# A decoder layer on one core: products of the identity in TensorE's waits of the last two rounds and between the two parts

## The chip, the cores and the metric

The kernel runs on one core of one Trainium2 chip. The metric is the device time of one execution in microseconds (us); of several runs the median is taken. Engines are named as in the profile: PE is TensorE (its weight loads stand apart as PEld), DVE is VectorE, ACT is ScalarE, POOL is GpSimd, SP is SyncE. The granted clock of PE has two levels here, 0.50 and 1.00 in the profile, which are 1.2 and 2.4 GHz.

## What is computed

One decoder layer in float32 on x of shape (8, 256, 256): a causal linear attention with normalised flows, a cross attention on a context of 256 rows, and a mixture of 8 experts with the best two for each row, each followed by a layer norm on the sum with its input.

```python
x = _layernorm(x + flow_attention_causal(x, Wq, bq, Wk, bk, Wv, bv, Wo, bo))
x = _layernorm(x + cross_attention(x, ctx_512, ...))
logits = x @ Ws + bs
topk_w, topk_idx = top_k(logits, 2)
h = silu(x @ Wg[e]) * (x @ Wu[e])
x = _layernorm(x + sum over the two experts of softmax(topk_w) * (h @ Wd[e]))
```

## The kernel before

The program has two parts, each a block in which every engine has its own instruction stream; a block ends with a barrier over all engines (line L386 in the profile).

The first part is a software pipeline over the 8 sequences: in round b, sequence b goes through the flow attention, sequence b - 1 through the cross attention, and sequence b - 2 through the end of the cross attention and the routing (`LAG = 2`), so there are 10 rounds, 0 to 9. Each engine has a function `round_of(b, lags)` that writes out by hand the order in which the pieces of the up to three sequences stand; rounds 3 to 7 run in a loop on the engine. Round 8 holds only the sequences 7 (cross attention) and 6 (routing), round 9 only the routing of sequence 7. On PE the pieces that matter here are, for a round b:

- `cross_out` (transposes of ox), `cross_project` (14 products at L1101 and L1102), `cross_kv`, `flow_project`: the projections.
- `cross_x` (transposes of x1, which DVE and POOL have normed), then `cross_q` and the k and v products, then `cross_stack` (8 pieces, each copied out by ACT).
- `cross_plain` (L1307, 8 pieces): scores, of which DVE takes the maximum (smax, L909); piece n + 2 waits for the maximum of piece n.
- `route_x` (transposes of x2) and `route_logits` (L1380), fp32 products with 48 columns.
- `cross_max` (L1314): transposes of neg_max; ACT copies them and moves them by DMA into xqS, for which the first `cross_score` waits.
- `cross_score` (L1325, 8 pieces) and `cross_mix` (L1336): scores again, ACT's exponentials (probs, L631) between them.
- `route_ranks` (L1389): fp32 products of the chosen experts with a triangle or with ones. DVE makes the row numbers from them (row_of, pos), and POOL scatters the rows of x2 into slots_x by indirect DMA (L504). The first part ends when these have landed.

PE's products on fp32r operands (the identity as identr among them) and on plain fp32 operands (the identity as ident) both occur.

In the second part DVE first makes the plan of the tiles (plan, 39 tiles of 128 rows); SP then loads the rows of tile 0 (xg), and PE begins with their transposes (L1836), the gate and up products (L1844, 344 columns) and the down products (L1880). After the last tile POOL gathers the rows back, and DVE adds and norms them.

PE's stream in the second part begins with one wait:

```python
            @block.tensor
            def _(pe):
                mm = nc.tensor.matmul
                pe.wait_ge(plan_ready, 1)
```

The banks of PSUM are named bank[0] to bank[7]; bank[0] to bank[3] lie in low_ps. In rounds 8 and 9 the flow attention has ended, and bank[0] holds nothing that is read; in the second part bank[0] takes the transposes of xg.

Of the kernel before, what the change touches and what calls it, by code (L numbers as in the profile page):

```python
# [23 lines left out]
P = 128  # L24
B, L, D = 8, 256, 256
H, DH = 16, 16
COPIES = 6
NI = L // P
# [23 lines left out]
def decoder_layer(nc, x, ctx_512, L0_attn_Wq, L0_attn_bq, L0_attn_Wk, L0_attn_bk, L0_attn_Wv, L0_attn_bv,  # L52
# [10 lines left out]
    with ExitStack() as stack:  # L63
# [322 lines left out]
        with nc.Block() as block:  # L386
# [704 lines left out]
            def _(pe):  # L1091
# [55 lines left out]

                def flow_x(b):
                    pe.wait_ge(x_loaded, count(b, 16, 16))
                    if is_first(b):  # L1150
                        pe.wait_ge(const_step, 2)
                    else:
                        pe.wait_ge(o_ready, count(b, NI, 0))
                    transposes(bank[0], x_in, NK).then_inc(xT_ps, 1)
# [238 lines left out]
                def round_of(b, lags):  # L1393
# [3 lines left out]
                    if 2 in lags:  # L1397
                        cross_out(b - 2)
                    if 1 in lags:
                        cross_kv(b - 1, 0)  # L1400
                        flow_project(b - 1)
                    if 2 in lags:
                        cross_project(b - 2)
                    if 0 in lags:
                        flow_qkv(b, 0)
# [21 lines left out]
                    if 1 in lags:  # L1427
                        cross_stack(b - 1, 6)
                        cross_stack(b - 1, 7)
                        cross_plain(b - 1, 0)  # L1430
                        cross_plain(b - 1, 1)
                    if 0 in lags:
                        flow_stack(b, 2)
                    if 1 in lags:
                        cross_plain(b - 1, 2)
                    if 0 in lags:
                        flow_stack(b, 3)
                    if 1 in lags:
                        cross_plain(b - 1, 3)
                    if 0 in lags:  # L1440
                        flow_stack(b, 4)
                    if 1 in lags:
                        cross_plain(b - 1, 4)
                    if 0 in lags:
                        flow_stack(b, 5)
                    if 1 in lags:
                        cross_plain(b - 1, 5)
                    if 0 in lags:
                        flow_stack(b, 6)
                    if 1 in lags:  # L1450
                        cross_plain(b - 1, 6)
                    if 2 in lags:
                        route_x(b - 2)
                    if 0 in lags:
                        flow_stack(b, 7)
                    if 1 in lags:
                        cross_plain(b - 1, 7)
                    if 2 in lags:
                        route_logits(b - 2)
                    if 1 in lags:  # L1460
                        cross_max(b - 1)
                    if 0 in lags:
                        flow_cumulate_weighted(b)
                    if 1 in lags:
                        cross_score(b - 1, 0)
                    if 2 in lags:
                        route_ranks(b - 2)
                    if 1 in lags:
                        cross_score(b - 1, 1)
                    if 0 in lags:  # L1470
                        flow_score(b, 0)
                    if 1 in lags:
                        cross_score(b - 1, 2)
                        cross_mix(b - 1, 0)
                    if 0 in lags:
                        flow_score(b, 1)
                    if 1 in lags:
                        cross_score(b - 1, 3)
                    if 0 in lags:
                        flow_cumulate_sources(b)  # L1480
                        flow_score(b, 2)
                    if 1 in lags:
                        cross_score(b - 1, 4)
                        cross_mix(b - 1, 1)
# [3 lines left out]
                    if 1 in lags:  # L1488
                        cross_score(b - 1, 5)
                    if 0 in lags:  # L1490
                        flow_score(b, 4)
                        flow_apply(b, 1)
                    if 1 in lags:
                        cross_score(b - 1, 6)
                    if 0 in lags:
# [5 lines left out]
                    if 1 in lags:  # L1501
                        cross_score(b - 1, 7)
                    if 0 in lags:
                        flow_apply(b, 2)
                        flow_score(b, 7)
                    if 1 in lags:
                        cross_mix(b - 1, 3)
                    if 0 in lags:
# [43 lines left out]
        with nc.Block() as block:  # L1552
# [275 lines left out]
            def _(pe):  # L1828
                mm = nc.tensor.matmul
                pe.wait_ge(plan_ready, 1)  # L1830
# [105 lines left out]
```

## Time and profile before

| what | value |
|---|---|
| median of 3 runs | 920.12 us (918.54 to 920.72) |
| profiled execution, its own time | 918.31 us |
| its span, first to last instruction | 916.5 us |
| mean granted clock of PE | 0.887 |
| PE busy | 725.1 us, 79% of the span, 5646 records |
| PEld busy | 623.7 us, 68% |
| DVE busy | 548.3 us, 60% |
| ACT busy | 319.0 us, 35% |
| POOL busy | 234.0 us, 26% |

The span is cut from one execution, whose own time is 1.8 us above the span. The shares are means over stages with different limits; what a change in one stage is worth is read from that stage. PE's matmul records overlap, since a matmul's end is later than the start of the next; so the pace of a run of products is read from the distance of their starts, not from the length of a record. In the rows of the timeline several equal instructions in a row are merged (x4), with the time from the first one's start to the last one's end; idle time of the engine before them and what ended it stand in brackets.

### The profile page before, as it was taken

The numbers are of one execution on the slowest core, as the hardware profiler recorded it, in microseconds if no ns is written. First come the engines' busy times: TensorE is split into PE (matmuls) and PEld (weight loads), VectorE is DVE, ScalarE is ACT, GpSimd is POOL, SyncE is SP. The second block draws the span as 40 slices with busy tenths as digits, with TensorE's granted clock in tenths as the row PEclk, the third lists the DMA queues.
The fourth block names the chain that finished last, engine by engine and source line by source line (L and its number), as shares of the span: only waits on it lengthen the run. The fifth ranks groups of instructions, "written<-read, shape, count | busy, mean of one in ns | idle before, by whom it ended". The sixth has DMA issues, their size and how long they took to land. (4 is left out here: it accounts for less than half of the span.)

```text
span 916.5 us, 16961 instructions
## 1 busy us (share of the span) xinstructions
PE 725.1 (79%) x5646; PEld 623.7 (68%) x5647; DVE 548.3 (60%) x1074; ACT 319.0 (35%) x564; POOL 234.0 (26%) x204
## 2 busy tenths in 40 slices
PE   1688798989989989899898652599999999999200
PEld 1657576676776766867767431599999999999200
DVE  4546669678586695786875512544544544545365
ACT  3315444554364444544543231122222222223000
POOL 5001001111011101110111012779968000000484
PEclk9859999998997997999888585699999999999755
DMA  7970000001000000000000000365531111111263
GB/s 240 408 293 13 1 7 25 29 13 37 6 23 24 6 24 25 15 35 6 11 24 1 17 19 35 116 220 186 172 127 40 40 34 40 40 34 35 86 176 116
DMA packets 39503, 64.16 MB, mean 70 GB/s; under 512 B 4640, under 2 KB 24752, under 8 KB 39472
## 3 DMA queue, kind: packets, MB, share of 16 engines
q1 hardware_dynamic: 31024, 36.22, 11.5%
q0 software_dynamic: 7040, 25.30, 8.3%
q10 hardware_dynamic: 1408, 2.23, 0.7%
q8 instruction: 19, 0.31, 0.1%
q14 instruction: 12, 0.10, 0.0%
HBM read 33.33 MB, written 30.28 MB: 69 GB/s over the span
## 5 line engine op out<-in xcount | busy, mean ns | idle before, releaser
L1759 DVE SCALAR_TENSOR_TENSOR gated<-tanh_g,gate_ps 128x688 f32<-128x688 f32 x39 | 34.0, 871 | 89.6 <-ACT tanh_g L1671 89.5
L844 DVE TENSOR_TENSOR masked<-low_ps,mask 128x768 f32<-128x768 f32 x64 | 61.1, 955 | 40.7 <-PE low_ps L1218 40.7
L504 POOL DMA_INDIRECT slots_x<-x,pos x32 | 32.0, 1000 | 191.4 <-DVE pos L999 184.1
L1671 ACT ACTIVATE tanh_g<-gate_ps 128x688 f32<-128x688 f32 x39 | 29.1, 746 | 145.4 <-PE gate_ps L1844 145.4
L1610 POOL DMA_INDIRECT back<-slots_y,back_row x32 | 31.1, 972 | 158.8 <-DMA slots_y<-yg 151.0
L1587 POOL TENSOR_TENSOR expert_lo<-raw_expert,expert_hi 128x2752 fp32r<-128x2752 f32 (+1 forms) x14 | 67.1, 4808 | 0.0
L485 POOL TENSOR_TENSOR rstd<-vare,minus_half 128x2 f32<-128x2 f32 x8 | 5.7, 717 | 233.1 <-DVE vare L871 233.1
L631 ACT ACTIVATE probs<-gate_ps 128x512 f32<-128x512 f32 x64 | 38.3, 598 | 72.1 <-PE up_ps L1325 63.9
L1880 PE MATMUL low_ps<-expert_hi,hiddenT_hi 128*128 x234 | 60.8, 296 | 1.1 <-ACT hiddenT_hi L1675 1.1
L1880 PE MATMUL low_ps<-expert_lo,hiddenT_hi 128*128 x234 | 57.6, 283 | 0.0
L1844 PE MATMUL gate_ps<-expert_hi,xgT_hi 128*128 x156 | 51.7, 332 | 2.7 <-ACT xgT_hi L1667 1.3
L1844 PE MATMUL up_ps<-expert_hi,xgT_hi 128*128 x156 | 53.3, 342 | 0.0
L1844 PE MATMUL gate_ps<-expert_lo,xgT_hi 128*128 x156 | 51.0, 327 | 0.0
L1844 PE MATMUL gate_ps<-expert_hi,xgT_lo 128*128 x156 | 50.4, 323 | 0.0
L1844 PE MATMUL up_ps<-expert_hi,xgT_lo 128*128 x156 | 50.2, 322 | 0.0
L1844 PE MATMUL up_ps<-expert_lo,xgT_hi 128*128 x156 | 50.0, 320 | 0.0
L1880 PEld LDWEIGHTS low_ps<-expert_hi,hiddenT_hi 128*128 128x128 f32 x234 | 44.3, 189 | 1.5 <-issue 1.5
L1325 PE MATMUL gate_ps<-xqS,xkS 64*128 64x256 f32 x128 | 35.4, 362 | 12.1 <-ACT probs L631 8.5
L1880 PEld LDWEIGHTS low_ps<-expert_lo,hiddenT_hi 128*128 128x128 f32 x234 | 44.6, 191 | 0.0
L1779 DVE COPY yg<-low_ps 128x256 f32<-128x256 f32 x39 | 16.6, 425 | 44.8 <-PE low_ps L1880 44.8
L909 DVE TENSOR_REDUCE smax<-gate_ps 128x4 f32<-128x1024 f32 x32 | 38.9, 1215 | 5.9 <-PE gate_ps L1307 5.9
L909 DVE TENSOR_REDUCE smax<-up_ps 128x4 f32<-128x1024 f32 x32 | 38.9, 1217 | 2.3 <-PE up_ps L1307 2.3
(315 smaller groups left out, 2178.0 us busy)
## 6 DMA issues: line engine op xcount, KB each, us to landing
slots_x<-zeros SPq DMA_DIRECT2D x8, 2048.0 KB, 19.4
raw_expert<-in_L_ffn_Wg_dram POOLq DMA_DIRECT2D x8, 688.0 KB, 4.9
raw_expert<-in_L_ffn_Wu_dram POOLq DMA_DIRECT2D x8, 688.0 KB, 5.8
raw_expert<-in_L_ffn_Wd_dram POOLq DMA_DIRECT2D x8, 640.0 KB, 7.0
xg<-slots_x SPq DMA_DIRECT2D x39, 128.0 KB, 2.0
slots_y<-yg SPq DMA_DIRECT2D x39, 128.0 KB, 1.7
x_in<-in_x_dram SPq DMA_DIRECT2D x8, 256.0 KB, 2.7
x_dram<-x ACTq DMA_DIRECT2D x8, 256.0 KB, 2.0
```

The lines of the kernel that those rows point to most:

```text
L504: nc.gpsimd.indirect_dma_start(out=slots_x, out_offset=bass.IndirectOffsetOnAxis(ap=pos[:, i, k:k + 1], axis=0), in_=x2[:, i, :], in_offse ...
L631: nc.scalar.activation(probs[:, h % PROBS].rearrange("p i l -> p (i l)"), bank[4 + 2 * (h % 2)][:], ACT.Exp, scale=QK_SCALE).then_inc(prob ...
L844: V.tensor_tensor(masked[:, 2 * p % MASKED:2 * p % MASKED + 2].rearrange("p r m l -> p r (m l)"), low_ps[:, 2:4, 0:3 * P], mask3[:].rearra ...
L909: V.tensor_reduce(smax[:, :, :, n].rearrange("p i r -> p r i"), (gate_ps, up_ps)[n % 2][:].rearrange("p r (i l) -> p r i l", i=NI), AX.X, ...
L1325: last = mm(bank[4 + 2 * r][:, j * L:(j + 1) * L], xkS[head_rows(r), p, cols(j)], xqS[head_rows(r), p, :], start=True, stop=True)
L1587: nc.gpsimd.tensor_tensor(expert_lo[:, slot, part], w[:, part], expert_hi[:, slot, part].bitcast(F32), ALU.subtract).then_inc(expert_ready, 1)
L1610: nc.gpsimd.indirect_dma_start(out=back[k][r][:], out_offset=None, in_=slots_y, in_offset=bass.IndirectOffsetOnAxis(ap=back_row[:, t, k:k ...
L1671: nc.scalar.activation(tanh_g[:], gate_ps[:, :, 0:HF], ACT.Tanh, scale=0.5).then_inc(tanh_g_ready, 1)
L1759: V.scalar_tensor_tensor(out=gated[:], in0=tanh_g[:], scalar=1.0, in1=gate_ps[:, :, 0:HF], op0=ALU.add, op1=ALU.mult).then_inc(gated_ready, 1)
L1779: V.tensor_copy(yg[r][:], bank[3][:, 0:D]).then_inc(y_ready, 1)
L1844: ins = mm(psum[:, half, 0:HF], t[:, k, :], part[:, bass.ds(slot, 1), w + k * F + half * HF:w + k * F + (half + 1) * HF] .rearrange("p e f ...
L1880: ins = mm(bank[3][:, 0:D], t_part[:, t, :], part[:, bass.ds(slot, 1), WD + t * D:WD + (t + 1) * D].rearrange("p e d -> p (e d)"), start=( ...
```

## The change

A function `stream(b, n)` on PE issues n products of the fp32r identity with itself (128 stationary columns, 256 moving columns) into bank[0], in the rounds 8 and 9 alone (`b >= B`, and b a number, not the loop's register). It is called at 22 places of `round_of`. In the second part PE issues 96 products of the fp32 identity with 64 of its columns ahead of its wait for the plan, also into bank[0]. Nothing reads these results, and no wait is added or taken away.

```diff
+GAP_STREAMS = 96
...
+                def stream(b, n):
+
+                    if isinstance(b, int) and b >= B:
+                        for _ in range(n):
+                            mm(bank[0][:, 0:2 * P].rearrange("p (n t) -> p n t", n=2), identr[:],
+                               identr[:].unsqueeze(1).to_broadcast([P, 2, P]), start=True, stop=True)
+
...
                     if 2 in lags:
                         cross_out(b - 2)
+                        stream(b, 6)
                     if 1 in lags:
                         cross_kv(b - 1, 0)
                         flow_project(b - 1)
                     if 2 in lags:
                         cross_project(b - 2)
+                        stream(b, 20)
...
                         cross_plain(b - 1, 0)
+                        stream(b, 3)
                         cross_plain(b - 1, 1)
+                        stream(b, 3)
...
                     if 2 in lags:
                         route_x(b - 2)
+                        stream(b, 4)
                     if 0 in lags:
                         flow_stack(b, 7)
                     if 1 in lags:
                         cross_plain(b - 1, 7)
+                        stream(b, 3)
                     if 2 in lags:
                         route_logits(b - 2)
+                        stream(b, 20)
                     if 1 in lags:
                         cross_max(b - 1)
+                        stream(b, 12)
                     if 0 in lags:
                         flow_cumulate_weighted(b)
                     if 1 in lags:
                         cross_score(b - 1, 0)
+                        stream(b, 2)
                     if 2 in lags:
                         route_ranks(b - 2)
                     if 1 in lags:
                         cross_score(b - 1, 1)
+                        stream(b, 2)
...
                     if 1 in lags:
                         cross_mix(b - 1, 3)
+                        stream(b, 4)
...
             @block.tensor
             def _(pe):
                 mm = nc.tensor.matmul
+                for _ in range(GAP_STREAMS):
+                    mm(bank[0][:, 0:P // 2], ident[:], ident[:, 0:P // 2], start=True, stop=True)
                 pe.wait_ge(plan_ready, 1)
```

Left out are the same lines again: `stream(b, 3)` behind each further cross_plain and `stream(b, 2)` behind each further cross_score.

PE in round 8, from the last plain scores (xkS, xqS) to the first shifted ones (xqS, xkS), before:

```order
L1114 MATMUL low_ps<-ident,x_139 128x128 x4
L1307 MATMUL up_ps<-xkS,xqS 128x256 x4
L1380 MATMUL low_ps<-router_w,x2T 128x48 x4
L1314 MATMUL gate_ps<-ident,neg_max 16x128 x2
L1325 MATMUL gate_ps<-xqS,xkS 128x256
```

The same place in the change:

```order
L1115 MATMUL low_ps<-ident,x_139 128x128 x4
L1153 MATMUL low_ps<-identr 128x256 x4
L1315 MATMUL up_ps<-xkS,xqS 128x256 x4
L1153 MATMUL low_ps<-identr 128x256 x3
L1388 MATMUL low_ps<-router_w,x2T 128x48 x4
L1153 MATMUL low_ps<-identr 128x256 x20
L1322 MATMUL gate_ps<-ident,neg_max 16x128 x2
L1153 MATMUL low_ps<-identr 128x256 x12
L1333 MATMUL gate_ps<-xqS,xkS 128x256
```

Nothing changed places; 27 products of the identity stand between the transposes of x2 and those of neg_max, and twelve behind them.

PE at the end of round 9 and the start of the second part, before:

```order
L1380 MATMUL low_ps<-router_w,x2T 128x48 x4
L1389 MATMUL low_ps<-chosen,tri_strict 128x48
L1389 MATMUL low_ps<-chosen,ones 128x48
L1389 MATMUL low_ps<-chosen,tri_strict 128x48
L1389 MATMUL low_ps<-chosen,ones 128x48 x2
L386 UNCONDITIONAL_BRANCH
L1827 UNCONDITIONAL_BRANCH
L1836 MATMUL low_ps<-ident,xg_187 128x128 x2
```

The same place in the change:

```order
L1388 MATMUL low_ps<-router_w,x2T 128x48 x4
L1153 MATMUL low_ps<-identr 128x256 x20
L1397 MATMUL low_ps<-chosen,tri_strict 128x48
L1397 MATMUL low_ps<-chosen,ones 128x48
L1397 MATMUL low_ps<-chosen,tri_strict 128x48
L1397 MATMUL low_ps<-chosen,ones 128x48 x2
L387 UNCONDITIONAL_BRANCH
L1857 UNCONDITIONAL_BRANCH
L1861 MATMUL low_ps<-ident 128x64 x96
L1868 MATMUL low_ps<-ident,xg_187 128x128 x2
```

The 96 products stand behind the branch that ends the first part and ahead of the transposes of tile 0.

## Rows read from the trace of the kernel before

**Rows 1.** Stretches: us from start, length, busy us (records) per engine, granted clock, DMA share, GB/s

```profile
570.00:581.00 11.00, 0.26 (x2) 0.29 (x2) 9.39 (x22) 3.86 (x2) 4.51 (x11) 0.50 0.60 204
...
590.00:855.00 265.00, 263.65 (x1922) 261.13 (x1922) 130.56 (x198) 70.02 (x114) 103.45 (x50) 1.00 0.25 84
```

**Rows 2.** Events of line L386, the end of the first part's block

```profile
L386 PEldq EVENT_SEMAPHORE  x1: 51/51/51, 570.0 to 570.0; - x1
```

**Rows 3.** Timeline between the parts: start, us, engine, line, what, [idle before <- releaser]

```profile
559.40 0.17 DVE L999 CAST pos<-pos_f 128x4 int32<-128x4 f32 x1
...
580.74 0.66 PE L1836 MATMUL low_ps<-ident,xg 128*128 128x128 f32 x2 [22.29 <-DMA xg<-slots_x]
```

**Rows 4.** Line L1389, the ranks: shortest, median, longest ns, first and last start

```profile
L1389 PEld LDWEIGHTS low_ps<-chosen,ones x48: 192/192/333, 160.4 to 558.0; 128*128 128x128 f32 x48
L1389 PE MATMUL low_ps<-chosen,ones x48: 275/275/413, 160.5 to 558.0; 128*128 128x48 f32 x48
```

**Rows 5.** Timeline, fp32 products with 48 columns, lower clock

```profile
514.72 1.94 PE L1380 MATMUL low_ps<-router_w,x2T 128*128 128x48 f32 x8
...
556.54 0.63 PE L1389 MATMUL low_ps<-chosen,ones 128*128 128x48 f32 x2
...
557.39 1.05 PE L1389 MATMUL low_ps<-chosen,ones 128*128 128x48 f32 x4
```

**Rows 6.** Timeline, fp32 products with 48 and 16 columns, upper clock

```profile
465.98 0.39 PE L1389 MATMUL low_ps<-chosen,ones 128*128 128x48 f32 x2
...
466.43 0.61 PE L1389 MATMUL low_ps<-chosen,ones 128*128 128x48 f32 x4
...
471.58 0.37 PE L1203 MATMUL low_ps<-econs,ones 128*128 128x16 f32 x2
471.80 0.38 PE L1203 MATMUL low_ps<-econs,tri 128*128 128x16 f32 x2
```

**Rows 7.** Stretches of 5 us in rounds 7 and 8

```profile
455.00:460.00 5.00, 5.00 (x25) 4.27 (x25) 3.15 (x3) 1.76 (x3) 0.00 (x0) 0.50 0.14 52
...
500.00:505.00 5.00, 4.88 (x36) 4.44 (x35) 1.34 (x3) 3.88 (x9) 0.00 (x0) 0.86 0.00 0
```

**Rows 8.** Timeline, fp32r products with 256 columns, upper and lower clock

```profile
487.22 0.29 PE L1101 MATMUL up_ps<-xattn_kv_hi,cT_lo 128*128 128x256 f32 x1
487.34 0.28 PE L1102 MATMUL up_ps<-bias_rows,onesr 128*128 128x256 f32 x1
...
496.27 0.42 PE L1101 MATMUL up_ps<-xattn_q_hi,x1T_lo 128*128 128x256 f32 x1
496.49 0.41 PE L1101 MATMUL up_ps<-xattn_q_hi,x1T_hi 128*128 128x256 f32 x1
```

**Rows 9.** Timeline of PE in round 8

```profile
493.60 0.66 PE L1114 MATMUL gate_ps<-ident,x 128*128 128x128 f32 x4 [2.04 <-DVE x L888]
...
513.98 0.80 PE L1307 MATMUL up_ps<-xkS,xqS 64*128 64x256 f32 x4
...
516.46 0.63 PE L1314 MATMUL gate_ps<-ident,neg_max 128*16 128x128 f32 x2
520.16 0.58 PE L1325 MATMUL gate_ps<-xqS,xkS 64*128 64x256 f32 x1 [3.08 <-DMA xqS<-neg_maxT]
```

**Rows 10.** Timeline, the seventh and eighth pair of scores of round 8

```profile
533.06 0.38 PE L1325 MATMUL gate_ps<-xqS,xkS 64*128 64x256 f32 x1 [1.17 <-ACT probs L631]
...
534.73 0.38 PE L1325 MATMUL gate_ps<-xqS,xkS 64*128 64x256 f32 x1 [0.17 <-ACT probs L631]
```

**Rows 11.** Timeline of PE in round 9

```profile
542.37 0.55 PE L1101 MATMUL up_ps<-xattn_out_hi,x1T_hi 128*128 128x256 f32 x1 [1.49 <-DVE x1T_lo L763]
...
549.39 1.12 PE L1114 MATMUL low_ps<-ident,x 128*128 128x128 f32 x4 [3.70 <-DVE x L946]
...
556.08 0.66 PE L1389 MATMUL low_ps<-chosen,tri_strict 128*128 128x48 f32 x2 [2.95 <-DVE chosen L980]
```

**Rows 12.** Timeline, first products of the second part

```profile
582.97 0.49 PE L1844 MATMUL gate_ps<-expert_lo,xgT_hi 128*128 x1
...
586.12 0.49 PE L1844 MATMUL up_ps<-expert_hi,xgT_hi 128*128 x1
```

More of the change, by code:

```diff
@@ L1439, in round_of @@
                         cross_plain(b - 1, 3)
+                        stream(b, 3)
                     if 0 in lags:
@@ L1443, in round_of @@
                         cross_plain(b - 1, 4)
+                        stream(b, 3)
                     if 0 in lags:
@@ L1447, in round_of @@
                         cross_plain(b - 1, 5)
+                        stream(b, 3)
                     if 0 in lags:
@@ L1451, in round_of @@
                         cross_plain(b - 1, 6)
+                        stream(b, 3)
                     if 2 in lags:
                         route_x(b - 2)
+                        stream(b, 4)
                     if 0 in lags:
@@ L1457, in round_of @@
                         cross_plain(b - 1, 7)
+                        stream(b, 3)
                     if 2 in lags:
                         route_logits(b - 2)
+                        stream(b, 20)
                     if 1 in lags:
                         cross_max(b - 1)
+                        stream(b, 12)
                     if 0 in lags:
@@ L1473, in round_of @@
                         cross_score(b - 1, 2)
+                        stream(b, 2)
                         cross_mix(b - 1, 0)
@@ L1478, in round_of @@
                         cross_score(b - 1, 3)
+                        stream(b, 2)
                     if 0 in lags:
@@ L1483, in round_of @@
                         cross_score(b - 1, 4)
+                        stream(b, 2)
                         cross_mix(b - 1, 1)
@@ L1489, in round_of @@
                         cross_score(b - 1, 5)
+                        stream(b, 2)
                     if 0 in lags:
@@ L1494, in round_of @@
                         cross_score(b - 1, 6)
+                        stream(b, 2)
                     if 0 in lags:
@@ L1502, in round_of @@
                         cross_score(b - 1, 7)
+                        stream(b, 2)
                     if 0 in lags:
```

## The prediction, made before the result was known

> **What bounds the kernel now.** I read the table of stretches first. From 590 to 855 us, in the second part, PE is busy 263.65 of 265.00 us at a granted clock of 1.00; the other engines are far below that, so this stretch lasts as long as PE's products last, and whatever moves its start moves the end of the kernel by as much. In the stretch before it, 570 to 581 us, PE does two records and the granted clock is 0.50, which is 1.2 GHz of the two levels 1.2 and 2.4 [rows 1]. The list of events of the line that closes the first part shows why nothing can be done earlier: PE passes the barrier between the parts at 570.0 us [rows 2]. The timeline then shows that the barrier hangs on a chain: the last row numbers (pos) are cast at 559.40, POOL scatters by them, and PE's first work of the second part, the transposes of tile 0, starts at 580.74, having waited 22.29 us for the load of xg [rows 3]. So PE has from 570.0 to 580.74, that is 10.7 us, that cost nothing if filled, and every us beyond is paid at the end. In the last two rounds (some 486 to 558 us) the chain goes through PE and back through DVE, ACT and DMAs, and PE's products there run partly at the lower level; what is saved on PE in that chain moves pos, and from pos to the barrier (10.6 us) all is of fixed length.
>
> **The gap between the parts: the large term.** GAP_STREAMS puts 96 products ahead of PE's wait for the plan, behind the barrier. Operands are plain fp32, 128 stationary columns and 64 moving ones. What does one cost? The existing fp32 products of the ranks show it: the kernel has 3 of them with ones in each of 8 rounds, 24, and the trace has 48 loads and 48 products for them, so one fp32 product is two records, each with its own load [rows 4]; two in a row on the same stationary tile are loaded again. At the lower clock the records start (557.39 - 556.54) / 4 = 0.213 us apart with 48 columns [rows 5]. At the upper one (466.43 - 465.98) / 4 = 0.112 us with 48 columns, and (471.80 - 471.58) / 2 = 0.11 us with 16 columns [rows 6]. A third of the columns costs the same, so it is the load of 128 columns that sets the pace, and 64 columns should cost what 48 do. The gap is then 96 x 2 = 192 records: 192 x 0.213 = 40.9 us at the lower level, 192 x 0.112 = 21.5 us at the upper. As the upper bound I take the row of logits, 8 records in 1.94 us, less the last one's own 0.41: 1.53 / 7 = 0.22, or 42.2 us [rows 4, 5]; the lower bound is 0.056 us a record, at which they would just fit the wait.
>
> Which level? After the barrier PE has stood still for over 11 us at 0.50 [rows 1]. The row nearest to such products is the stretch 455 to 460 us: PE is busy 5.00 of 5.00 us, with loads for 4.27, doing short products and transposes between many loads, and the granted clock stays at 0.50 all through [rows 7]. The gap's products are of that kind, more load than product. I therefore take the lower level throughout: 40.9 us, so tile 0 starts 40.9 - 10.7 = **30.2 us late**, and since PE is the bound from there on, all of it reaches the end. What is queued behind them on PE is the whole second part; ACT, DVE, POOL and SP are ready earlier and wait for it.
>
> The Trainium skill, "TensorE: Matmul & The Clock Gate", section "LDWEIGHTS (loading the stationary operand)", prices a load at its columns divided by 1.2, an estimated 107 ns for 128. By it the 192 records would take an estimated 20.5 us at either level, end 9.8 late and give some 925 us; the trace agrees at the upper level (0.11) and not at the lower (0.213, measured twice over), the row decides, and this gets no chance of its own.
>
> **The last two rounds: the small term.** A product of stream() is fp32r with 256 columns. Such products start 0.12 us apart at the upper level and 0.22 at the lower [rows 8], and they stand where the diff calls stream(): 106 in round 8, 50 in round 9. Along the chain:
> 1. Six ahead of the k product cost 6 x 0.12 = 0.7 us at once; twenty more (2.4 us) go into a wait of 2.04 us before the transposes of x1 at 493.60 [rows 9] (2.2 us from the start of a next product): those start 0.9 late.
> 2. The 14 products of q follow; at the upper level they save 14 x (0.22 - 0.12) = 1.4, less 0.9: 0.5 early. The eight copies of the stacks on ACT hide most of what the stacks save; I take 0.3 more, less rounding: 0.7 early at the first plain score.
> 3. The maxima on DVE set the pace of the plain scores, and three products (0.36 us) fit beside them. But from the last plain score at 513.98 to the transposes of neg_max at 516.46 there are 2.48 us now [rows 9]; with the score at the upper level (0.36), three products (0.36), logits (8 x 0.112 = 0.9) and twenty products (2.4) it is 4.0. The last plain score comes 0.9 early, so the transposes come 0.6 late.
> 4. The wait for the DMA of neg_maxT, 3.08 us before the first score at 520.16 [rows 9], covers twelve products (1.4). The transposes gain 0.3: score 0 is 0.3 to 0.4 late.
> 5. From score 0 at 520.16 to score 7 at 534.73 there are 14.57 us for seven steps; at the upper level a step is 534.73 - 533.06 = 1.67 us, so 11.7 [rows 9, 10]. Two products in each lie beside the exponentials, and I charge 0.3 for the steps with a mix: 2.6 gained, 2.2 early in sum.
> 6. The projection of round 9 (14 products from 542.37 on) would gain 1.4; before it PE waits 1.49 us for DVE [rows 11] and has little to do, so I take half, 0.7.
> 7. In round 9 the transposes of x2 gain 0.5, the logits 1.0, the ranks 1.1 (half taken, 0.5). Twenty products fit the 3.70 us before the transposes and twenty the 2.95 before the ranks [rows 11]. That is 2.0.
>
> Sum: 2.2 + 0.7 + 2.0 = **4.9 us early** at the barrier. Bounds: 7 us if nothing stands in the way of the chain, and 1 us late if the twenties run at the lower level (2 us more at each of three places). If PE's waits are filled, what is late next is DVE (maxima, norms) and ACT (exponentials), which no step here touches.
>
> **Sum.** -4.9 + 30.2 = +25.3. The profiled execution took 918.31 us (span 916.5), which gives 943.6; the median of the runs shown, 920.12, is 1.8 above it, and against it I forecast **945.4 us**. This case's own range is 941 to 952 (gap 40.9 to 42.2, rounds -7 to +1, a little for the phase in which the first tile of the second part finds the clock).
>
> **Rivals.**
> A. The gap's products lift the clock. Take it that they run low for as long as the second part's first products do now: some 13 of these, 0.29 us apart ((586.12 - 582.97) / 11 [rows 12]), 3.8 us. Then 18 records go at 0.213 (3.8 us) and 174 at 0.112 (19.5): 23.3 us, 12.6 late. The first tile then starts at the upper level, where its 13 products are half as far apart, and gives back 1.9. 920.1 - 4.9 + 12.6 - 1.9 = **925.9**. For it: PE is busy without a pause. Against it: the stretch of [rows 7], busy without a pause and low.
> The Trainium skill states this rival as the rule (same page, "Part 1: The HAM clock gate", "What's actually happening"): the throttled state is the default, and activity releases it. By that rule the time is A's; [rows 7] speak against it for this kind of activity.
> B. Faster: the products fit the wait. This needs 10.7 us for 96, 0.112 us each, and so one record for a product, or no reload of the identity. Then they end at 570.0 + 10.8, nothing is late, and tile 0 starts at the upper level: 920.1 - 4.9 + 0.1 - 1.9 = **913.4**. It decides where a record costs 0.056 us or less; no row shows under 0.11, and [rows 4] show two records each. For it speaks only that 96 x 0.112 meets the wait so well.
> C. The change doesn't do in the rounds what it says: the clock stays low there. Then twenty products are 4.4 us: the transposes of neg_max come 5 late, the ranks 1.4, x2 0.7, x1 0.9, and the plain scores about 2. 920.1 + 30.2 + 10 = **960**. Against it: from 496.27 on products of the same kind run back to back [rows 8], and from 500 to 505 us the granted clock is 0.86 in the mean [rows 7].
>
> **How the numbers follow.** Forecast 0.72, A 0.15, B 0.07, C 0.04, no change that can be told 0.02. About 0.2% (1.8 us) is what a measurement here can tell from no change. B alone is faster: 0.07; same 0.02; slower 0.91. The range must take in A to leave out no more than 2 in 10: 924 to 952 holds A with some room on either side and the forecast's own range.
>
> **What would show it.** In the changed kernel's timeline: 192 records of the identity in the gap, 0.213 us apart, from 565 to 606, the granted clock 0.50 there, and tile 0's transposes 41 us behind the barrier rather than 10.7. The barrier itself near 565 rather than 570.0, scores 1.67 us apart from the first on, the transposes of neg_max later behind the last plain score than now. Wrong would be: a granted clock of 1.00 in the gap (A), one record per product or a start of tile 0 by 11 us behind the barrier (B), a barrier at 570 or later (C).

## The result and the profile after

| | before | after |
|---|---|---|
| median of 4 runs | 919.33 us (917.95 to 920.72) | 943.0 us (935.47 to 946.65) |
| ratio, 95% interval | | 1.0247 [1.0181, 1.0313] |
| profiled execution, span | 918.31, 916.5 us | 944.18, 942.4 us |
| mean granted clock of PE | 0.887 | 0.893 |
| PE busy, records | 725.1 us, 5646 | 776.0 us, 5994 |

The change makes the kernel 2.5% slower. The 348 further records are the 156 products of `stream` and the 192 of the gap. In code after the change a line number is higher by 1 to 32, so that L386 is L387 and L1836 is L1868.

First the end of the first part, from the events of the line with the barrier, to be held against [rows 2]:

```profile
L387 PEldq EVENT_SEMAPHORE  x1: 51/51/51, 567.6 to 567.6; - x1
```

Then PE's timeline between the parts, the one that answers to [rows 3] and [rows 12]:

```profile
567.72 41.19 PE L1861 MATMUL low_ps<-ident 128*128 128x64 f32 x192 [11.68 <-PEq L387]
608.71 0.64 PE L1868 MATMUL low_ps<-ident,xg 128*128 128x128 f32 x2
...
610.90 0.49 PE L1876 MATMUL gate_ps<-expert_lo,xgT_hi 128*128 x1
...
613.77 0.49 PE L1876 MATMUL gate_ps<-expert_hi,xgT_lo 128*128 x1
```

And the stretches (us from start, length, busy us and records of PE, PEld, DVE, ACT and POOL, granted clock, DMA share, GB/s), of which the one from 576 us on answers to [rows 1] and the one at 500 us to [rows 7]:

```profile
500.00:505.00 5.00, 3.93 (x32) 3.78 (x32) 1.05 (x3) 4.02 (x9) 0.58 (x1) 1.00 0.00 0
522.00:528.80 6.80, 6.35 (x37) 4.11 (x36) 1.69 (x11) 2.82 (x7) 2.60 (x3) 0.50 0.11 39
529.00:536.00 7.00, 5.35 (x56) 3.10 (x56) 0.00 (x0) 4.83 (x9) 1.14 (x2) 1.00 0.11 40
576.00:607.00 31.00, 31.00 (x148) 31.00 (x147) 3.19 (x2) 0.00 (x0) 26.18 (x15) 0.50 0.44 155
615.00:880.00 265.00, 262.61 (x1924) 260.75 (x1923) 132.61 (x201) 70.41 (x116) 79.22 (x36) 1.00 0.21 68
```

The barrier is passed at 567.6 us, 2.4 earlier than before (in this trace the transposes of ox in round 8 start 0.16 later, at 486.65 and not 486.49). Then 192 records run without a pause, 41.0 us from the first one's start to tile 0's transposes, 0.2135 us each, at a granted clock of 0.50 throughout: in the stretch from 576 us on PE and its loads are both busy 31.00 of 31.00 us. Tile 0 starts at 608.71 and not at 580.74, 28.0 us late. From there on the kernel is the one before: PE busy for 262.61 of 265.00 us at 1.00. From tile 0 to the end it takes 942.4 - 608.7 = 333.7 us, where before it was 916.5 - 580.7 = 335.8, so 2.1 of the 28.0 are given back. The page's groups by cost have the products as a line of their own, with the wait ahead of them, which is the barrier:

```profile
L1861 PE MATMUL low_ps<-ident 128*128 128x64 f32 x192 | 41.2, 421 | 11.7 <-PEq L387 11.7
```

Last PE's timeline in the two rounds, for [rows 9 to 11]:

```profile
494.51 0.60 PE L1115 MATMUL gate_ps<-ident,x 128*128 128x128 f32 x4
...
513.32 0.50 PE L1315 MATMUL up_ps<-xkS,xqS 64*128 64x256 f32 x4
...
515.02 2.62 PE L1153 MATMUL low_ps<-identr 128*128 128x256 f32 x20
517.49 0.38 PE L1322 MATMUL gate_ps<-ident,neg_max 128*16 128x128 f32 x2
...
520.94 0.38 PE L1333 MATMUL gate_ps<-xqS,xkS 64*128 64x256 f32 x1 [1.65 <-DMA xqS<-neg_maxT]
...
523.60 0.58 PE L1333 MATMUL gate_ps<-xqS,xkS 64*128 64x256 f32 x1
...
528.88 0.38 PE L1333 MATMUL gate_ps<-xqS,xkS 64*128 64x256 f32 x1
...
530.55 0.38 PE L1333 MATMUL gate_ps<-xqS,xkS 64*128 64x256 f32 x1 [0.74 <-ACT probs L632]
...
531.42 1.07 PE L1344 MATMUL gate_ps<-probs,xv 128*32 128x256 f32 x16
532.42 0.38 PE L1333 MATMUL gate_ps<-xqS,xkS 64*128 64x256 f32 x1
...
534.26 0.38 PE L1333 MATMUL gate_ps<-xqS,xkS 64*128 64x256 f32 x1 [0.91 <-ACT probs L632]
...
536.12 0.38 PE L1333 MATMUL gate_ps<-xqS,xkS 64*128 64x256 f32 x1
...
543.76 0.36 PE L1102 MATMUL up_ps<-xattn_out_hi,x1T_hi 128*128 128x256 f32 x1 [0.78 <-DVE x1T_lo L764]
...
545.38 0.28 PE L1103 MATMUL up_ps<-bias_rows,onesr 128*128 128x256 f32 x1
...
554.73 0.42 PE L1397 MATMUL low_ps<-chosen,tri_strict 128*128 128x48 f32 x2 [0.49 <-DVE chosen L981]
```

The twenty products at 515.02 end behind the maxima: the transposes of neg_max start 4.17 us behind the last plain score and not 2.48. The scores begin at 520.94 and the eighth pair stands at 536.12, so that seven steps take 15.18 us, more than the 14.57 of before: from 522 to 528.8 us the granted clock is 0.50, and a record of a score is 0.58 long at 523.60 and 0.38 from 528.88 on. Behind them everything is at the upper level, and the ranks start 1.35 us earlier than before.

The runs of one kernel spread more than the runs before the change had shown, from which the prediction took 0.2% for what can be told: on the chips of the experiments the kernel before took 906 to 925 us, and the runs of most of the others lie 13 us or more apart. Below, medians are therefore given with the number of runs, and the reasons are read from distances inside a trace. The ratios leave out runs in a slower state and are not quotients of the medians beside them, which are those of all runs.

### The profile page after: what moved, and what is told of

Read it like the earlier page. It is cut to its first block and busy times, and to the rows that moved or that the text cites. A ratio compares the mean times of both kernels' runs of the same rounds, so it can differ in the third digit from the quotient of the medians.

```text
span 942.4 us, 17657 instructions
## 1 busy us (share of the span) xinstructions
PE 776.0 (82%) x5994; PEld 675.6 (72%) x5995; DVE 548.4 (58%) x1074; ACT 318.7 (34%) x564; POOL 234.2 (25%) x204
## 5 line engine op out<-in xcount | busy, mean ns | idle before, releaser
L1861 PE MATMUL low_ps<-ident 128*128 128x64 f32 x192 | 41.2, 421 | 11.7 <-PEq L387 11.7
L1861 PEld LDWEIGHTS low_ps<-ident 128*128 128x128 f32 x192 | 41.0, 333 | 11.8 <-issue 11.8
L1697 ACT CAST xgT_hi<-low_ps 128x256 fp32r<-128x256 f32 x39 | 14.6, 373 | 87.9 <-PE low_ps L1868 87.9
```

Source lines behind the costliest of these rows:

```text
L1861: mm(bank[0][:, 0:P // 2], ident[:], ident[:, 0:P // 2], start=True, stop=True)
```

## The experiments

The theory after the result: the loss is the gap's 192 records at 0.2135 us against a wait of some 10.7 us; the two rounds gain some 2.5 us, and what is missing of the 4.9 was lost where the clock fell among the scores. The rivals: that products in the gap cost by their mere presence ahead of the plan, or that no choice of operand lifts the clock there; and, for the rounds, that the scores are paced by ACT or by the two products behind each. All kernels compute the whole layer. The times expected for e1_rounds_only, e2_gap_only, e3_gap24 and e4_gap_wide count from a kernel before of some 919 us; on the chip on which these ran it took 915.6, so some 3.7 us have to be taken off them.

Distances in us, each read from one trace; the first columns count from the transposes of ox in round 8 (L1114 before, 486.49 us in the trace before):

| kernel | neg_max | score 0 | score 7 | ranks, round 9 | barrier | barrier to tile 0 | tile 0 to end |
|---|---|---|---|---|---|---|---|
| before | 29.97 | 33.67 | 48.24 | 69.59 | 83.5 | 10.7 | 335.8 |
| after | 30.84 | 34.29 | 49.47 | 68.08 | 80.9 | 41.1 | 333.7 |
| e1_rounds_only | 30.81 | 34.27 | 51.51 | 70.11 | 83.0 | 11.0 | 334.6 |
| e2_gap_only | 30.18 | 33.88 | 50.58 | 71.49 | 85.4 | 41.1 | 333.7 |
| e3_gap24 | 30.82 | 34.27 | 49.29 | 67.89 | 80.8 | 10.5 | 334.4 |
| e4_gap_wide | 30.82 | 34.27 | 49.29 | 67.89 | 80.8 | 11.0 | 332.0 |
| e5_cols128 | 30.82 | 34.28 | 49.47 | 68.08 | 81.0 | 24.2 | 331.8 |
| e6_no20 | 28.70 | 32.16 | 48.20 | 68.23 | 81.1 | 10.6 | 332.0 |
| e7_fill_dma | 28.70 | 32.16 | 44.87 | 63.48 | 76.4 | 10.4 | 332.6 |
| e8_trim | 28.05 | 31.51 | 46.46 | 65.77 | 78.7 | 10.3 | 332.5 |
| e9_best | 28.02 | 31.48 | 45.68 | 64.29 | 77.2 | 10.6 | 331.8 |
| e10_wide_only | 30.20 | 33.90 | 50.60 | 71.52 | 85.5 | 10.2 | 332.6 |

And the times:

| kernel | median (runs) | before on the same chip (runs) | ratio, 95% interval |
|---|---|---|---|
| e1_rounds_only | 913.59 (12) | 915.6 (29) | 0.9949 [0.9909, 0.9989] |
| e2_gap_only | 946.79 (6) | 915.6 (29) | 1.0326 [1.0264, 1.0388] |
| e3_gap24 | 913.13 (12) | 915.6 (29) | 0.9961 [0.9922, 1.0000] |
| e4_gap_wide | 911.47 (12) | 915.6 (29) | 0.9956 [0.9919, 0.9992] |
| e5_cols128 | 923.65 (12) | 915.44 (19) | 1.0057 [1.0014, 1.0101] |
| e6_no20 | 907.96 (6) | 915.44 (19) | 0.9883 [0.9851, 0.9915] |
| e7_fill_dma | 910.8 (8) | 915.44 (19) | 0.9920 [0.9885, 0.9956] |
| e8_trim | 903.13 (6) | 915.44 (19) | 0.9884 [0.9853, 0.9914] |
| e9_best | 905.04 (6) | 917.69 (17) | 0.9864 [0.9819, 0.9909] |
| e10_wide_only | 914.82 (12) | 917.69 (17) | 0.9985 [0.9941, 1.0028] |

**One part at a time.** e1_rounds_only drops the products of the gap:

```diff
-                for _ in range(GAP_STREAMS):
-                    mm(bank[0][:, 0:P // 2], ident[:], ident[:, 0:P // 2], start=True, stop=True)
```

> The change without the 96 products of the gap; the 156 products of rounds 8 and 9 stay. Theory (the loss lies in the gap alone, and the rounds gain what the trace after shows at the barrier, 2.4 us): 917 us, 915 to 918.5, tile 0's transposes 10.7 us behind the barrier. Rival (the products in the rounds stand in the way of the chain and cost as much as they bring): 920 us or more, barrier at 570 or later.

e2_gap_only keeps them and empties `stream`:

```diff
-                    if isinstance(b, int) and b >= B:
+                    if False:
```

> The 96 products of the gap alone, none in the rounds. Theory (192 records 0.213 us apart at the lower clock level, 40.9 us against a wait of 10.7): +30.2 us, 949 us (947 to 951), and the distance from the barrier to tile 0's transposes is 41 us. Rival (the gap costs less by itself, as its products lift the clock in the middle in some executions): 931 to 942, a mean granted clock above that of the kernel before, and a wide spread between executions.

The rounds alone are 0.5% faster; the gap alone is 3.3% slower, and its median stands 31.2 us above that of before. PE's timeline of e2_gap_only at the gap:

```profile
571.48 41.20 PE L1861 MATMUL low_ps<-ident 128*128 128x64 f32 x192 [11.67 <-PEq L387]
612.47 0.63 PE L1868 MATMUL low_ps<-ident,xg 128*128 128x128 f32 x2
```

The 192 records take the same 41.0 us, and tile 0 waits for them as in the change. The whole loss is in the gap. In e1_rounds_only the seven score steps took 17.24 us, more than in any other trace here, as the granted clock was 0.50 for most of them:

```profile
517.10:530.60 13.50, 12.61 (x72) 7.83 (x71) 1.69 (x11) 5.90 (x13) 3.94 (x4) 0.50 0.12 40
```

So products in the rounds do not make sure of the upper level among the scores, though every score has two of them behind it.

**As many as fit.** e3_gap24 issues 24 products in the gap, 48 records:

```diff
-GAP_STREAMS = 96
+GAP_STREAMS = 24
```

> The whole change with 24 products in the gap in place of 96. Theory (only what goes beyond the wait is paid): 48 records x 0.213 = 10.2 us, under 10.7, so tile 0's transposes start 10.7 us behind the barrier and the time is that of the rounds alone, 917 us (915 to 918.5). The clock stays low in the gap, so nothing is gained there. Rival (any product ahead of PE's wait delays the start of the second part, by its loads or its instructions): 920 to 928. Rival A (they lift the clock): tile 0 at the upper level, 2 us less, 913 to 916.

PE's timeline:

```profile
558.11 10.47 PE L1861 MATMUL low_ps<-ident 128*128 128x64 f32 x48 [11.66 <-PEq L387]
568.50 0.66 PE L1868 MATMUL low_ps<-ident,xg 128*128 128x128 f32 x2
...
570.73 0.49 PE L1876 MATMUL gate_ps<-expert_lo,xgT_hi 128*128 x1
571.01 0.49 PE L1876 MATMUL gate_ps<-expert_hi,xgT_lo 128*128 x1
```

48 records in 10.4 us end as xg lands. Tile 0 starts 10.5 us behind the barrier, as before, and the loss is gone. So it is the number of products that costs, not that they stand ahead of the plan. But they bring nothing there either: tile 0's first products are still 0.28 us apart, and what e3_gap24 gains on before, e1_rounds_only gains too.

**Wider products in the gap.** e5_cols128 keeps the 96 products and streams 128 columns, not 64; e4_gap_wide streams 256 columns, 18 times.

```diff
-                    mm(bank[0][:, 0:P // 2], ident[:], ident[:, 0:P // 2], start=True, stop=True)
+                    mm(bank[0][:, 0:P], ident[:], ident[:], start=True, stop=True)
```

> The change with 128 moving columns in place of 64 in its 96 products of the gap: the same 192 records and the same 192 loads, twice the columns. Theory (a load sets the pace whatever the columns, and twice the columns under the same loads lift the clock): the first records 0.213 us apart as before, then 0.112 from where the granted clock goes to 1.00; 22 to 26 us from the barrier to tile 0's transposes, not 41, and tile 0 at the upper level: 10.5 to 14 us slower than the kernel before on the same chip, 926 to 931 where that has 916. Rival (the columns don't matter, the clock stays low behind the barrier): 41 us and 943 to 946. Rival (the columns set the pace): over 0.25 us a record at the lower level.

```diff
-GAP_STREAMS = 96
+GAP_STREAMS = 18
...
-                    mm(bank[0][:, 0:P // 2], ident[:], ident[:, 0:P // 2], start=True, stop=True)
+                    mm(bank[0][:, 0:2 * P].rearrange("p (n t) -> p n t", n=2), ident[:],
+                       ident[:].unsqueeze(1).to_broadcast([P, 2, P]), start=True, stop=True)
```

> The whole change, with 18 products in the gap in place of 96, on the same fp32 identity but with 256 moving columns in place of 64 (two records each, 36 in all). Theory (the 64-column products kept the clock low because they are more load than product; wide ones lift it): some 8 records at 0.47 us, then 28 at 0.215, 9.8 us, which fits the wait; granted clock 1.00 at tile 0, whose products start 0.16 us apart in place of 0.29: 2 us less than the rounds alone, 915 us (913 to 917). Rival (the barrier or plain fp32 keep the clock low whatever the columns): 36 x 0.47 = 16.9 us, tile 0 is 6 us late, 922 to 925.

The stretches and the timeline of e5_cols128 in the gap:

```profile
561.70:567.00 5.30, 5.30 (x25) 5.30 (x26) 4.07 (x13) 3.79 (x2) 3.97 (x10) 0.50 0.44 135
567.20:585.00 17.80, 17.80 (x161) 17.80 (x161) 5.76 (x9) 0.00 (x0) 13.17 (x4) 1.00 0.28 97
```

```profile
561.66 24.29 PE L1861 MATMUL low_ps<-ident 128*128 128x128 f32 x192 [11.67 <-PEq L387]
585.78 0.38 PE L1868 MATMUL low_ps<-ident,xg 128*128 128x128 f32 x2
```

With twice the columns the same 192 records take 24.1 us and not 41.0. The first 25 go at (5.30 / 25) = 0.21 us, as in the change; then the granted clock is 1.00, and 161 take 17.80 us, 0.11 each. The loads are the same in number and size, and both engines are busy all the time in both kernels; only the columns behind each load differ. That is rival A of the prediction, which had put 23.3 us on this and given it to the 64 columns; with 128 it is what happens. It is not a matter of one trace: all twelve runs of e5_cols128, at most 930.56 us, lie below all ten of the change and of e2_gap_only, at least 935.47, if on another chip. By the ratio of 1.0057 it is some 5 us slower than before, and not the 10.5 to 14 expected: against the trace before, its own has 13.5 us more between the barrier and tile 0, but 2.5 less ahead of the barrier and 4.0 less behind the start of tile 0.

e4_gap_wide ends in time and lifts the clock on the way. Its timeline:

```profile
555.51 11.05 PE L1861 MATMUL low_ps<-ident 128*128 128x256 f32 x36 [11.68 <-PEq L387]
566.40 0.38 PE L1869 MATMUL low_ps<-ident,xg 128*128 128x128 f32 x2
...
568.15 0.32 PE L1877 MATMUL gate_ps<-expert_lo,xgT_hi 128*128 x1
568.31 0.32 PE L1877 MATMUL gate_ps<-expert_hi,xgT_lo 128*128 x1
```

Tile 0 starts 11.0 us behind the barrier and its products are 0.16 us apart from the first on. The 36 records took 10.9 us and not the 9.8 expected: from 555.5 to 561.6 us 14 of them, and not 8, ran at 0.50. From tile 0 to the end it takes 332.0 us. The last column of the table of distances divides by this: 331.8 to 332.6 us in the seven kernels with 128 or 256 columns in the gap, whose tile 0 begins at the upper level, and 333.7 to 335.8 in the five others, where it begins at the lower one. In the times it does not show: the ratio of 0.9956 is not told from e3_gap24's 0.9961.

**The twenty behind the logits.** In round 8 they make the transposes of neg_max late. e6_no20 is e4_gap_wide without them:

```diff
-                def stream(b, n):
+                def stream(b, n, last=None):
...
-                        for _ in range(n):
+                        for _ in range(n if last is None or b == B else last):
...
                         route_logits(b - 2)
-                        stream(b, 20)
+                        stream(b, 0, 20)
```

> As the kernel with 18 wide products in the gap, without the twenty products between the logits and the transposes of neg_max in round 8 (round 9 keeps its twenty). Theory (these stand in the way of the chain by 1.0 us or more): the transposes of neg_max 3.0 us behind the last plain score in place of 4.2, and the first score as much earlier; from the transposes of ox in round 8 to the barrier 79.6 us in place of 80.8, some 1 us less in all. Rival (they hold the clock up for the scores): the scores run low for longer, the transposes come earlier but the last score does not, 81 to 83 us to the barrier.

PE's timeline from the last plain score on, and two stretches further on:

```profile
513.89 0.50 PE L1315 MATMUL up_ps<-xkS,xqS 64*128 64x256 f32 x4
...
515.93 0.39 PE L1322 MATMUL gate_ps<-ident,neg_max 128*16 128x128 f32 x2 [0.17 <-DVE neg_max L916]
```

```profile
522.60:532.80 10.20, 9.37 (x56) 5.19 (x56) 0.00 (x0) 4.55 (x9) 3.94 (x4) 0.50 0.15 53
543.10:546.40 3.30, 3.30 (x15) 3.30 (x16) 0.00 (x0) 0.00 (x0) 0.00 (x0) 0.50 0.00 0
```

Both sides came true in part. The transposes of neg_max now start as soon as DVE has the maxima, 2.04 us behind the last plain score and not 4.17, and score 0 is 2.1 us earlier. But the granted clock is 0.50 for 10.2 us among the scores and again in the projection of round 9, the seven steps take 16.04 us, and at the barrier nothing is left: 81.1 us, against 80.8. The ratio of 0.9883 is lower than e4_gap_wide's all the same, but not by this edit as far as the traces tell: from the transposes of ox to the end e6_no20 takes 423.7 us and e4_gap_wide 423.8.

**Products into the DMA's wait.** e7_fill_dma is e6_no20 with 26 products, not 12, behind the transposes of neg_max, where PE waits for their DMA:

```diff
                         cross_max(b - 1)
-                        stream(b, 12)
+                        stream(b, 26)
```

> As the last, and 26 products in place of 12 behind the transposes of neg_max, in the wait for the DMA of neg_maxT (3.3 us from start to start, 26 x 0.118 = 3.1). Theory (the scores of the change ran low because this wait was half empty): granted clock 1.00 through the scores, seven steps of 1.7 to 1.85 us in place of 15.2 in all, 77.5 us from the transposes of ox to the barrier, 2 us less than the last kernel. Rival (the clock falls there all the same, by the small work of the ranks): 15 us for the seven steps and no gain.

The timeline, and the stretch around it:

```profile
522.15 0.39 PE L1322 MATMUL gate_ps<-ident,neg_max 128*16 128x128 f32 x2 [0.17 <-DVE neg_max L916]
522.29 3.35 PE L1153 MATMUL low_ps<-identr 128*128 128x256 f32 x26
525.61 0.38 PE L1333 MATMUL gate_ps<-xqS,xkS 64*128 64x256 f32 x1
...
538.32 0.38 PE L1333 MATMUL gate_ps<-xqS,xkS 64*128 64x256 f32 x1
```

```profile
505.00:559.00 54.00, 44.93 (x367) 35.51 (x365) 23.58 (x76) 17.71 (x34) 6.58 (x7) 1.00 0.06 21
```

The 26 products take 3.35 us and fit: score 0 stands 3.46 us behind the transposes, as it did with twelve. In this execution the granted clock is 1.00 from 505 to 559 us without a break, the seven steps take 538.32 - 525.61 = 12.71 us, and the barrier is 4.7 us nearer than in e6_no20. The times do not show it (medians 910.8 and 907.96). In the two profiled executions, 914.58 and 912.78 us, that is because rounds 0 to 7, the same code in both, ended at 493.45 us in this one and at 487.23 in the other; for the medians the reason is not shown.

**Fewer products.** e8_trim takes from e7_fill_dma the six behind ox in round 8, three of the twenty before x1, one of the gap, and those behind the scores 2 to 7:

```diff
                         cross_out(b - 2)
-                        stream(b, 6)
+                        stream(b, 0, 6)
...
                         cross_project(b - 2)
-                        stream(b, 20)
+                        stream(b, 17, 20)
...
                         cross_score(b - 1, 2)
-                        stream(b, 2)
```

> As the last, and fewer products on the path: none of the six ahead of the k product in round 8, 17 in place of 20 ahead of the transposes of x1, none behind the scores 2 to 7, 17 in the gap. Theory (each of these costs what it takes on the path, 0.9 at x1 and 0.17 at each step of the scores, and the clock holds without them): x1's transposes 7.1 us behind those of ox, as before the change, steps of 1.67 us, 75.7 us to the barrier; 10 us less than the kernel before, 905 where that has 916. Rival (without them the clock falls in the scores or ahead of q): as the last kernel or slower.

```profile
514.30:525.00 10.70, 8.36 (x64) 3.63 (x57) 0.00 (x0) 5.89 (x11) 3.59 (x4) 0.50 0.15 51
```

Of the scores the rival was right: in this stretch among them the granted clock is 0.50, although the wait for the DMA is as full as in e7_fill_dma, and the seven steps take 14.95 us. The 0.7 us gained at x1 stays (neg_max at 28.05). The median is nevertheless the lowest here. In the trace the rounds 0 to 7 make the difference to e7_fill_dma, since they ended at 478.54 us; from the transposes of ox to the end it takes 421.5 us, where e7_fill_dma takes 419.4 and the kernel before 430.0.

e9_best puts the products behind the scores back:

```diff
                         cross_score(b - 1, 2)
+                        stream(b, 2)
```

> Products only where PE has a wait to fill in rounds 8 and 9: no six and 17 instead of 20 ahead of the transposes of x1 in round 8, none behind its logits, 26 behind its maxima, two behind every score, and 17 products of the identity with 256 columns in the gap. Distances are from the transposes of ox of round 8. Theory (each stretch of products is worth the level at which the chain's own products behind it run): the clock stays at 1.00 from the products of q to the end of the scores; x1 at +7.1 (7.86 before this edit), neg_max's transposes at +28.0, seven score steps in 12.7 us, the ranks at +62.7, tile 0 at about +86.0, tile 0 to the end 332.5 us; by the trace some 10 us less than before, which is 905 where the kernel before has 915. Rival (without the six the clock falls ahead of q or in the scores, and the fewer products save nothing): seven steps in 14 to 16 us, the ranks at +65 or later, and the time that the trace gives is 908 or more.

Two stretches among the scores:

```profile
516.50:520.30 3.80, 3.06 (x25) 2.54 (x26) 1.69 (x11) 2.26 (x5) 0.00 (x0) 1.00 0.00 0
520.40:523.80 3.40, 3.40 (x26) 1.59 (x22) 0.00 (x0) 1.09 (x2) 2.79 (x3) 0.50 0.22 77
```

x1 and neg_max came where the theory had them, 7.13 and 28.02 us, and so did the second part, 331.8 us. The score steps did not: 14.20 us with one stretch of 3.4 us at 0.50, where 12.7 were expected, and the ranks at 64.3 lie between the two sides. Whether the unbroken upper level of e7_fill_dma is owed to the six and the three products or to where that execution stood is open; one trace of each can't tell. It has the lowest ratio of the ten, 0.9864, which its interval does not tell from those of e6_no20 and e8_trim, and its six runs lie within 903.4 to 907.2 us. From the transposes of ox to the end its trace has 419.6 us, 10.4 less than the trace before, as the theory had it.

**The gap alone, wide.** e10_wide_only has the rounds as before and 17 wide products in the gap (the edit of `stream` of e2_gap_only with that of e4_gap_wide):

```diff
-GAP_STREAMS = 96
+GAP_STREAMS = 17
...
-                    if isinstance(b, int) and b >= B:
+                    if False:
```

> The rounds as before, with no products; in the gap 17 products of the identity with 256 columns. Theory (the first tile of the second part pays for a low clock, and products that end with the load of xg and have lifted the clock by then give that back): tile 0 starts 10.7 to 11.0 us behind the barrier, as before, its products are 0.16 us apart and not 0.29, tile 0 to the end takes 332.0 us and not 335.8 (or the 334.4 that kernels with a low clock there showed); 2 to 3.5 us less than before: 911.5 to 913.4 where the kernel before has 915.4. Rival (the products end late, or the clock comes up no sooner than without them): tile 0 at 12 us or more behind the barrier, or products 0.29 us apart, and a time of 915 to 917.

```profile
569.32 9.98 PE L1861 MATMUL low_ps<-ident 128*128 128x256 f32 x34 [11.68 <-PEq L387]
579.41 0.42 PE L1869 MATMUL low_ps<-ident,xg 128*128 128x128 f32 x2
...
581.63 0.32 PE L1877 MATMUL gate_ps<-expert_lo,xgT_hi 128*128 x1
581.79 0.32 PE L1877 MATMUL gate_ps<-expert_hi,xgT_lo 128*128 x1
```

By the trace the theory holds: tile 0 10.2 us behind the barrier, its products 0.16 us apart, and 332.6 us to the end, 3.2 less than in the trace before and 2 less than in e1_rounds_only and e3_gap24. By the times it is not settled: the ratio is 0.9985, and the interval holds 1. One of its twelve runs, at 1241.71 us, stands far outside all others; its mean granted clock was 0.549, where the others have 0.888 to 0.904.

## Why the prediction was right, and where it was not

The forecast was 945.4 us, or 943.6 against the profiled execution; the median came out at 943.0, and the profiled execution at 944.18. The mechanism forecast is the one that the trace and e2_gap_only show. The small term was off by half, and a gain that the sum did not have made up for it: against the profiled execution before, the barrier came 2.5 us less early than forecast and the second part took 2.1 us less, so that the sum is within 0.6 us by luck.

- **The gap, the large term.** 192 records, each with its own load, at 0.213 us from [rows 5]: 40.9 us forecast, 41.0 measured. The delay of tile 0 behind the barrier was to be 30.2 us and is 41.1 - 10.7 = 30.4. The lower level throughout is what the stretch from 576 to 607 us shows. [Rows 7], from which it was taken, could not carry it, though, so here the right level was in part luck. Most of the time from 455 to 460 us goes to products that stream 256 columns, like those of the timeline's line below, and not to short ones. And in the stretch behind it, with PE busy for 5.00 of 5.00 us once more, the mean clock is 0.62, and from 465 to 470 us it is 1.00. So the lower level ended there without a pause of PE, and by that row it might have ended in the gap as well; with 128 columns in e5_cols128 it did. Both lines are of the trace before:

```profile
457.31 1.09 PE L1135 MATMUL low_ps<-identr,k_parts 128*128 128x256 f32 x4
```

```profile
460.00:465.00 5.00, 5.00 (x19) 4.07 (x19) 3.49 (x17) 0.36 (x1) 0.00 (x0) 0.62 0.01 3
```

- **Rival A** needed the products to lift the clock. With 64 columns they did not; with 128 they did, and cost 24.1 us against its 23.3 (e5_cols128). The Trainium skill, "TensorE: Matmul & The Clock Gate", section "Part 1: The HAM clock gate (the "warmup" mystery)", says that activity releases the throttled state; e5_cols128 agrees, with a clock of 1.00 from 567.2 us on, and the change does not, with 31.00 of 31.00 us busy at 0.50.
- **Rival B** needed 0.056 us a record; none is under 0.11. Its mechanism, products that end with the wait, is real with a quarter of them (e3_gap24).
- **Rival C** is refuted by the stretch at 500 us, where the clock is 1.00 after 0.86 in [rows 7], and by the twenty products at 515.02, which take 2.62 us where it had 4.4. Among the scores the clock did fall.
- **Items 1 and 2 of the small term** were x1 0.9 late and the first plain score 0.7 early; measured are 494.51, 0.91 late, and 505.07, 0.8 early.
- **Item 3** had the transposes of neg_max 0.6 late; they are 1.03 late, and score 0 is 0.78 late where item 4 had 0.3 to 0.4. 0.2 of this is the last plain score, which came 0.66 early and not 0.9.
- **Item 5 is the step that failed.** It took 1.67 us for each of the seven steps and so 12.0 in all, with the upper level from the first score on. They took 15.18. Of the 3.2 missing, some 2.5 are the clock, which fell to 0.50 among the scores: e7_fill_dma, where it stayed at 1.00, has 12.71. Why it fell is open. That the products ran out in the wait for the DMA fits e7_fill_dma, where they fill it, but e8_trim and e9_best fill it with the same 26 products and fell to 0.50 for 10.7 and 3.4 us. The other 0.7 is the step's size, for which 0.3 was charged. The first step, with the ranks in it, takes 1.92 in e7_fill_dma. A step with no mix between its scores still is 530.55 - 528.88 = 1.67 at the upper level, but with one it is 532.42 - 530.55 = 1.87, and the step behind that 534.26 - 532.42 = 1.84. The 1.67 of [rows 10] is a step with a mix, too: there the mix began 0.43 us behind its score, as the line of the trace before below shows, and with two products in between it begins 0.87 behind it, at 531.42. So score 7 is 1.4 late and not 2.2 early. The 14.57 of before were a good execution, too: with the same rounds e2_gap_only and e10_wide_only took 16.7.

```profile
533.49 1.07 PE L1336 MATMUL up_ps<-probs,xv 128*32 128x256 f32 x16
```

- **Items 6 and 7** gained more than I took: the projection 1.3 and not 0.7 (it starts 1.39 late and its last product, at 545.38, 0.1 late), and the rest 2.5 and not 2.0, of which the ranks starting at 554.73 show 1.45. In sum the barrier is 2.4 early where 4.9 was forecast.
- **What the sum had nothing for** is the second part, 2.1 us shorter. 0.2 of it lies in the first tile, and 0.8 in one step, from the transposes of the fifth tile to those of the sixth (7.65 us before, 6.82 now). 1.2 to 1.4 of the 2.1 is also there in e1_rounds_only and e3_gap24, whose tile 0 is not late and starts at the same low clock; it may be the execution and not the change. This stays open.

How much of the small term is the change and how much the execution, the kernels with the same rounds show. The rounds without products reach the barrier at 83.5, 85.4 and 85.5 us (before, e2_gap_only, e10_wide_only), those with the change's products at 80.9, 83.0, 80.8, 80.8 and 81.0 (after, e1_rounds_only, e3_gap24, e4_gap_wide, e5_cols128). The means are 84.8 and 81.3, so the products of the rounds are worth some 3.5 us, between the 4.9 forecast and the 2.4 of the one pair of traces; the two groups come within 0.5 us of each other.

## What to carry to other kernels

Products put into a wait cost what they take beyond it: count the records, price one at the clock level that holds there, and stop at the wait's length; here 96 products of two loads each were four times what fitted. Where the aim is the clock, try more than one shape and read the granted clock: behind the same load, products with 64 columns ran at 0.50 for 41 us here, and with 128 and 256 columns the gap ended at 1.00. Whether products that fill a wait up to the work behind it hold the clock is not shown: 26 of them did among the scores in one trace of three. Before an edit worth 0.3% is judged by its time, look at how far runs of the same kernel lie apart, and use distances between fixed points of a trace where they lie further apart than that.

## What the runs showed of the hardware that was not expected

A granted clock of 0.50 lasted through 41.0 us in which PE and its loads were busy without a pause, and 128 columns behind each load, not 64, brought 1.00 with the same loads. A record of 64 or 128 columns takes the same time at the lower level, 0.2135 and 0.21 us, as does one of 48 [rows 5], so up to there the columns do not set it; the load of 128 columns, the same in all, is what remains. With 256 columns the moving side sets it, as a record takes twice that: in e10_wide_only 11 take 4.70 us at 0.50 (569.4 to 574.1 us) and 24 take 5.20 at 1.00 (574.2 to 579.4 us).

Executions of one kernel differ by some 2% (but for the one of 1241.71 us), before and after alike: 906.05 to 924.88 us for the kernel before in 17 runs on one chip. In the traces the rounds 0 to 7, the same code in all kernels, ended between 474.6 and 493.5 us, and an execution with a lower mean granted clock is as a rule a longer one: e1_rounds_only ran 904.89 us at 0.920 and 922.06 at 0.899.
